# A one-layer language tower: expert products in split fp32r form, the last results on three engines, and two GpSimd tasks at other places

## What was changed

- For the rows 0 to 5 an expert result is the sum of six fp32r products instead of two fp32 ones: high by high, high by low and low by high, for each half of the hidden columns. GpSimd splits the expert weights once, in group 4; for every row ScalarE rounds the hidden values (`hidden_high`) and GpSimd takes the rest (`hidden_low`).
- Last results: of row 6 GpSimd keeps two and VectorE has two; of row 7 result 1 is scaled by ScalarE, in eight pieces, and summed by GpSimd (`scale_out`, `sum_scaled`). Four bias products of row 7 change their places. VectorE's scratch moves into `prob`.
- GpSimd's copy of the next row's values (`xa`) stands three groups later (row 0 as before), its gathers two groups earlier (rows 0 to 2 as before).

```diff
-    "gather": -18, ..., "xa": -9,
+    "gather": -20, ..., "xa": -6,
-MOVED = {("k1", 0): -2, ...
+MOVED = {("xa", 0): -3, ("gather", 0): 2, ("gather", 1): 2, ("gather", 2): 2, ("k1", 0): -2, ...
-ON_POOL = {B - 2: (0, 1, 2), B - 1: ()}
-ON_DVE = ((B - 2, 3), (B - 1, 0), (B - 1, 1), (B - 1, 2), (B - 1, 3))
+ON_POOL = {B - 2: (0, 1), B - 1: (1,)}
+ON_DVE = ((B - 2, 2), (B - 2, 3), (B - 1, 0), (B - 1, 2), (B - 1, 3))
...
+        def sum_scaled(pool):
+            pool.wait_ge(emptied["y1"], B)
...
+            GP.tensor_tensor(yc[:, 0:4, :], yb[:, 1, 0:4, :], yb[:, 1, 4:8, :], ALU.add).then_inc(mix_step, 1)
...
+            GP.tensor_tensor(yc[:, 0:2, :], yc[:, 0:2, :], yc[:, 2:4, :], ALU.add).then_inc(mix_step, 1)
...
+            GP.tensor_tensor(yc[:, 0, :], yc[:, 0, :], yc[:, 1, :], ALU.add).then_inc(mix_step, 1)
...
+            GP.tensor_tensor(res[1][:, 1, :], yc[:, 0, :], h1[(B - 1) % H1_BUFS][:, 1, :], ALU.add).then_inc(res_ready, 1)
+        def split_expert_weights(pool):
+            pool.wait_ge(late_loaded, LATE_ALL)
+            GP.tensor_copy(wd_hi[:, :, :], wd[:, :, :]).then_inc(wd_split, 1)
+            pool.wait_ge(wd_split, 1)
+            GP.tensor_tensor(wd_lo[:, :, :], wd[:, :, :], wd_hi[:, :, :].bitcast(FP32), ALU.subtract).then_inc(wd_split, 1)
+        def hidden_low(pool, b):
+            pool.wait_ge(hid_high, b + 1)
+            pool.wait_ge(gate_in, b + 1)
+            GP.tensor_tensor(hid_lo[:, :, :], hid[b % 2][:, :, :], hid_hi[:, :, :].bitcast(FP32), ALU.subtract).then_inc(hid_low, 1)
...
                 for b in due(s, "power0"):
                     inverse_std(pool, b, 0)
+                for b in due(s, "gate"):
+                    if b < B - 2:
+                        hidden_low(pool, b)
+                if s == 4:
+                    split_expert_weights(pool)
...
+        def hidden_high(act, b):
+            act.wait_ge(emptied["hid1"], b + 1)
+            at_least(act, filled["y3"], b)
+            AC.activation(hid_hi[:, :, :], hid[b % 2][:, :, :], ACT.Copy).then_inc(hid_high, 1)
+        def scale_out(act):
+            act.wait_ge(filled["y1"], B)
+            act.wait_ge(coef_ready, B)
+            act.wait_ge(res_ready, mixed_before(B - 2, 2))
+            for e in range(NE):
+                ins = AC.activation(yb[:, 1, e, :], bank("y1", B - 1)[:, e * C:(e + 1) * C], ACT.Copy, scale=coef[1][:, 1, e:e + 1])
+            ins.then_inc(emptied["y1"], 1)
...
                 for b in due(s, "gate"):
+                    if b < B - 2:
+                        hidden_high(act, b)
                     gate_weights(act, b)
+                if s == LAST - 1:
+                    scale_out(act)
...
-                        for j in range(J):
+                        for j in (0, 2, 3):
                             scale_experts(dve, b, j)
...
-                        scale_experts(dve, B - 2, J - 1)
+                        for j in (2, 3):
+                            scale_experts(dve, B - 2, j)
...
+        def split_experts(pe, b, j):
+            name = f"y{j}"
+            claim(pe, name, b)
+            if b == 0:
+                pe.wait_ge(wd_split, 2)
+            pe.wait_ge(hid_low, b + 1)
+            terms = [(m, h, w) for m in range(M) for h, w in ((hid_hi, wd_hi), (hid_hi, wd_lo), (hid_lo, wd_hi))]
+            for k, (m, h, w) in enumerate(terms):
+                last = PE.matmul(bank(name, b)[:, :], h[:, m, j * P:(j + 1) * P], w[:, m, :], start=(k == 0), stop=(k == len(terms) - 1))
+            last.then_inc(filled[name], 1)
...
         def experts(pe, b, j):
+            if b < B - 2:
+                split_experts(pe, b, j)
+                return
+            if b == B - 1 and j > 1:
+                expert_bias(pe, b, j)
             for m in range(M):
                 expert_part(pe, b, j, m)
...
                             for j in range(2):
                                 expert_bias(pe, B - 2, j)
+                            expert_bias(pe, B - 1, 0)
                         project_out(pe, b, 3, u)
...
                     if b == B - 1:
-                        expert_bias(pe, B - 1, 3)
                         expert_part(pe, B - 2, 3, 0)
...
                     if b == B - 2:
                         expert_bias(pe, b, 3)
-                        for j in range(3):
-                            expert_bias(pe, B - 1, j)
+                        expert_bias(pe, B - 1, 1)
```

More of the change, by code:

```diff
@@ L51 @@
 OTHERS = {
-    "gather": -18, "logits": -12, "alpha": -11, "blend": -11, "moments0": -10, "power0": -10, "normal0": -9, "xa": -9,
+    "gather": -20, "logits": -12, "alpha": -11, "blend": -11, "moments0": -10, "power0": -10, "normal0": -9, "xa": -6,
     "moments1": 10, "power1": 10, "normal1": 11, "route": 15, "out": 24}
@@ L58 @@
 WHEN = {**dict(BEFORE + BEHIND), **OTHERS}
-MOVED = {("k1", 0): -2, ("row1", 0): 1, ("parts1", 0): 1, ("shift1", 0): 1}
+MOVED = {("xa", 0): -3, ("gather", 0): 2, ("gather", 1): 2, ("gather", 2): 2, ("k1", 0): -2, ("row1", 0): 1, ("parts1", 0): 1, ("shift1", 0): 1}
 MOVED.update({(f"stackk{h}", 0): 2 - h for h in range(H)})
@@ L146, in lm_tower @@
         wd = sb("wd", [P, M, NE * C])
+        wd_hi = sb("wd_hi", [P, M, NE * C], FP32R)
+        wd_lo = sb("wd_lo", [P, M, NE * C], FP32R)
         rank = sb("rank", [P, NE])
@@ L185, in lm_tower @@
         hid = [sb(f"hid{n}", [P, M, T]) for n in range(2)]
+        hid_hi = sb("hid_hi", [P, M, T], FP32R)
+        hid_lo = sb("hid_lo", [P, M, T], FP32R)
         bias = sb("bias", [2 * BR, NE * C], FP32R)
@@ L198, in lm_tower @@
         yc = sb("yc", [P, NE, C])
-        yw = [sb(f"yw{n}", [P, NE, C]) for n in range(2)]
         ysum = sb("ysum", [P, J, C])
@@ L239, in lm_tower @@
         bias_ready = sem("bias_ready")
+        wd_split, hid_high, hid_low = sem("wd_split"), sem("hid_high"), sem("hid_low")
         link_sem = {name: sem(f"link_{name}") for name in LINKS}
@@ L392, in mix @@
         def mix(pool, b, j):
-            if j not in ON_POOL.get(b, range(J)):
+            if b == B - 1 or j not in ON_POOL.get(b, range(J)):
                 return
@@ L414, in mix @@
             GP.tensor_tensor(res[b % 2][:, j, :], yc[:, 0, :], h1[b % H1_BUFS][:, j, :], ALU.add).then_inc(res_ready, 1)
+        def sum_scaled(pool):
+            pool.wait_ge(emptied["y1"], B)
+            before = mixed_before(B - 1, 1)
+            k = 4 * before
+            pool.wait_ge(out_stored[1], 16 * (B // 2 - 1))
+            pool.wait_ge(res_ready, before)
+            GP.tensor_tensor(yc[:, 0:4, :], yb[:, 1, 0:4, :], yb[:, 1, 4:8, :], ALU.add).then_inc(mix_step, 1)
+            pool.wait_ge(mix_step, k + 1)
+            GP.tensor_tensor(yc[:, 0:2, :], yc[:, 0:2, :], yc[:, 2:4, :], ALU.add).then_inc(mix_step, 1)
+            pool.wait_ge(mix_step, k + 2)
+            GP.tensor_tensor(yc[:, 0, :], yc[:, 0, :], yc[:, 1, :], ALU.add).then_inc(mix_step, 1)
+            pool.wait_ge(mix_step, k + 3)
+            GP.tensor_tensor(res[1][:, 1, :], yc[:, 0, :], h1[(B - 1) % H1_BUFS][:, 1, :], ALU.add).then_inc(res_ready, 1)
[8 more added lines that the diff above has]
+            GP.tensor_tensor(hid_lo[:, :, :], hid[b % 2][:, :, :], hid_hi[:, :, :].bitcast(FP32), ALU.subtract).then_inc(hid_low, 1)
         @block.gpsimd
@@ L450, in _ @@
                     gather(pool, b)
+                if s == LAST - 1:
+                    sum_scaled(pool)
         AC = nc.scalar
@@ L785, in scale_experts @@
             dve.wait_ge(out_stored[b % 2], 16 * (b // 2))
-            yk = yw[k % 2]
+            yk = prob[:, k % 2, :].rearrange("p (e c) -> p e c", c=C)
             V.tensor_tensor(yk[:, :, :], bank(f"y{j}", b)[:, :].rearrange("p (e c) -> p e c", c=C),
@@ L915, in claim @@
                 pe.wait_ge(p_done, NT * B)
-                if b == B - 1 and name != "y0":
+                if b == B - 1 and name in ("y1", "y2"):
                     pe.wait_ge(emptied[f"y{int(name[1]) - 1}"], b)
+                if b == B - 1 and name == "y3":
+                    pe.wait_ge(tail_step, 1)
                 return
```

## The computation

```python
def ffn(x, W1, b1, Wg, bg, Wd, bd):          # x: 8 x 512 x 64, W1: 64 x 256, Wd: 8 x 256 x 64
    H = gelu(xf @ W1 + b1)
    probs = softmax(H @ Wg + bg)
    assign = argmax(probs)
    for e in range(8):
        y = H @ Wd[e] + bd[e]
        out = out + where((assign == e)[:, None], probs[:, e:e + 1] * y, 0.0)
    return out
h = tok(x); h = h + attn(layernorm(h)); h = h + ffn(layernorm(h))
```

## Where the time went without the edit

| | us |
|---|---|
| median of 3 runs | 464.36 (464.31 to 464.76) |
| the profiled execution, its own time | 464.41 |
| its span in the trace | 462.6 |
| TensorE (PE) busy | 439.1 (95%) |
| VectorE (DVE) busy | 330.5 (71%) |
| ScalarE (ACT) busy | 236.7 (51%) |
| GpSimd (POOL) busy | 194.6 (42%) |
| mean of one GpSimd product of 128 x 512 values (L406) | 1.046 |
| GpSimd's idle time ahead of the copy of the values (L374), ended by the context product | 46.3 |

### Profiler output for the unedited kernel

The page is one execution under the profiler, slowest core; times in us unless marked ns, Lnnn a source line. Parts: engine busy times, 40 slices in busy tenths (PEclk is TensorE's granted clock), DMA queues, the critical chain, the costliest instruction groups (busy, mean ns, idle before and its releaser), DMA issues.

```text
span 462.6 us, 7365 instructions
## 1 busy us (share of the span) xinstructions
PE 439.1 (95%) x2053; PEld 254.7 (55%) x2053; DVE 330.5 (71%) x901; ACT 236.7 (51%) x454; POOL 194.6 (42%) x278
## 2 busy tenths in 40 slices
PE   7788899999999999999999999999999899989994
PEld 6764465556645656565555555565554456444551
DVE  2587669786677778587777878687777667671647
ACT  1144555656645573457645573457544473457430
POOL 5384014431436424682437424772037314541471
PEclk9998999999999999999999999999999899999998
DMA  6153242432222224133223223132213222100000
GB/s 140 42 128 96 59 102 72 112 76 73 68 72 72 69 65 102 30 85 74 74 56 80 71 70 95 38 91 60 69 36 81 68 68 71 48 3 1 13 0 23
DMA packets 24532, 30.66 MB, mean 66 GB/s; under 512 B 9084, under 2 KB 11372, under 8 KB 24492
## 3 DMA queue, kind: packets, MB, share of 16 engines
q1 hardware_dynamic: 22668, 27.34, 23.5%
q0 software_dynamic: 1536, 2.46, 2.4%
q10 hardware_dynamic: 288, 0.39, 0.4%
HBM read 4.09 MB, written 1.05 MB: 11 GB/s over the span
## 4 chain that ended last, share of the span: by engine, by line
PE 73%; DVE 12%; issue 7%; POOL 4%; ACT 3%; DMA 0%; ACTq 0%; POOLq 0%; DVEq 0%
PE ctx_ps L957 24%; PE st_ps L946 10%; PE s_ps L934 10%; PE sh_ps L1063 8%; PE sh_ps L1033 6%; DVE neg_max L633 4%; PE sh_ps L1048 3%; PE sh_ps L988 3%; PE sh_ps L964 2%; PE sh_ps L992 2%; DVE sq L686 1%; PE sh_ps L993 1%; PE s_ps L1063 1%; DVE raw_q L700 1%; PE sh_ps L978 1%
## 5 line engine op out<-in xcount | busy, mean ns | idle before, releaser
L459 ACT ACTIVATE prob<-st_ps 128x512 f32<-128x512 f32 x256 | 138.5, 593 | 103.9 <-PE st_ps L946 101.4
L633 DVE TENSOR_REDUCE neg_max<-s_ps 128x1 f32<-128x512 f32 x256 | 165.4, 682 | 17.8 <-PE s_ps L934 17.5
L957 PE MATMUL ctx_ps<-prob,xa 128*64 128x512 f32 x512 | 126.2, 615 | 0.0
L934 PE MATMUL s_ps<-kst,qst 96*128 96x512 f32 x256 | 108.5, 465 | 2.1 <-DVE neg_max L633 1.8
L946 PE MATMUL st_ps<-qst,kst 98*128 98x512 f32 x256 | 83.3, 403 | 1.5 <-ACT prob L459 1.5
L382 POOL TENSOR_TENSOR zsum<-z 128x256 f32<-128x256 f32 x31 | 22.5, 725 | 111.0 <-DVE z L732 111.0
L957 PEld LDWEIGHTS ctx_ps<-prob,xa 128*64 128x64 f32 x512 | 31.6, 138 | 61.1 <-issue 43.0
L934 PEld LDWEIGHTS s_ps<-kst,qst 96*128 96x128 f32 x256 | 46.3, 190 | 25.5 <-DVE neg_max L633 10.8
L946 PEld LDWEIGHTS st_ps<-qst,kst 98*128 98x128 f32 x256 | 48.5, 191 | 15.9 <-ACT prob L459 4.7
L1063 PE MATMUL sh_ps<-wd,hid 128*128 128x512 f32 x96 | 46.9, 611 | 0.1
L368 POOL TENSOR_TENSOR rstd<-var,half 128x4 f32<-128x4 f32 x16 | 16.5, 1030 | 67.4 <-DVE var L678 67.4
(11 more groups left out here) (126 smaller groups left out, 522.1 us busy)
## 6 DMA issues: line engine op xcount, KB each, us to landing
qst<-raw_q SPq DMA_DIRECT2D x189, 64.0 KB, 2.0
kst<-raw_k SPq DMA_DIRECT2D x183, 64.0 KB, 2.0
out<-res SPq DMA_DIRECT2D x8, 128.0 KB, 1.7
qst<-shift_t SPq DMA_DIRECT2D x62, 4.0 KB
rows<-emb,idx POOLq DMA_INDIRECT x32, 2.9
wd<-WdT SPq DMA_DIRECT2D x1, 512.0 KB, 5.3
w_raw<-weights SPq DMA_DIRECT2D x2, 240.0 KB, 4.3
kst<-raw_k ACTq DMA_DIRECT2D x6, 64.0 KB, 2.1
```

The lines of the kernel that those rows point to most:

```text
L459: AC.activation(prob[:, t % P_BUFS, :], st_ps[t % ST_BANKS][:, :], ACT.Exp, scale=-1.0).then_inc(p_done, 1)
L633: V.tensor_reduce(neg_max[:, n:n + 1], s_ps[(NT * b + n) % S_BANKS][:, :], AX.X, ALU.min).then_inc(max_done, 1)
L934: PE.matmul(s_ps[k % S_BANKS][:, :], qst[b % 2][0:3 * R, h, c * P:(c + 1) * P], kst[b % 2][0:3 * R, h, :], start=True, stop=True).then_inc ...
L957: last = PE.matmul(ctx_ps[d * C:(d + 1) * C, :], xa[b % 2][:, c, :], prob[:, (2 * m + d) % P_BUFS, :], start=(c == 0), stop=(c == J - 1))
```

## Timing with the edit

Change in run time: -1.5%.

The changed kernel takes 457.35 us (456.86 to 460.37, 4 runs) against 464.56 for the kernel before in the same comparison: a ratio of 0.9848 (0.981 to 0.9885), 7.2 us less where 9.4 were forecast. The profiled execution took 456.86 us, with a span of 454.9.

What follows compares the result with a forecast made beforehand. The prediction took TensorE's own issue rate as the bound: 464.4 - 8.2 (split) + 0.7 (waits) - 1.9 (end) = 455.0 us, 8 times in 10 within 452.3 to 459.0.

Steps and rivals of the forecast that it cites:

- TensorE bounds the middle rows, and six fp32r products are cheaper than two fp32 ones: Middle rows: TensorE busy 53.73 of 54 us; an expert result takes 1.38 us instead of 1.72, 8.2 us over 24 results.
- I count no stall: Expert products: GpSimd's low half is ready near 178.2, before use at 180.06; only about 0.7 us of gain taken off.
- The later copy of the values frees GpSimd, not TensorE: GpSimd's copy of the next row's values, placed later: relieves GpSimd only; no gain for TensorE was put in the sum.
- The end, 1.9 us: Last results: VectorE hands one of four 1.93 us results to ScalarE and GpSimd; with bias products moved, about 1.9 us less.
- The 0.5 us ahead of the transposes: Kernel's end: fewer bias products stand ahead of the last transposes, saving about 0.5 us.

## Afterwards

### Why the prediction had the direction right and came out 2.4 us too fast

The main cause of the measured gain is the split: with the expert products alone put back to fp32 the kernel took 461.95 us instead of 457.35, so it brings 4.6 us. It was forecast at 8.2, and the difference is the main error, made up in part by a gain that was not forecast. (A row's four expert results are numbered 0 to 3; the context product is the one whose starts mark the groups.)

- **TensorE bounds the middle rows, and six fp32r products are cheaper than two fp32 ones: right.** Products start 0.23 to 0.34 us apart; result 2 saves 0.32 us a row and result 3 saves 0.27 in the rows 0 to 4, against 0.34 forecast. In row 5 the group with result 3 took 6.78 us before and after.
- **"I count no stall", with 0.7 us taken off: wrong, and this is the step that failed.** The argument looked at the operand alone, GpSimd's low half, which came 1.5 us ahead of its use (280.42 and 281.89). It left out the output bank. Results 0 and 1 share one, and VectorE emptied it behind its layer norm, ranking and routing. In the kernel before it was empty 0.09 us ahead of result 1, which started 5.06 us behind the context product. With result 0 shorter, but the copy of the values at its old place, result 1 still started 5.02 us behind it, and in the changed kernel 5.36, for the reason in the next point. So what result 0 saved became idle time in front of result 1 (in the changed kernel 2.4 us in five waits). The group with both results took 7.85 to 7.92 us before and 7.87 to 7.90 after. With the bank emptied ahead of the ranking it took 7.16 and the kernel 452.72 us. The 0.7 us taken off was for waits of this kind and too small: of the 7.5 us left, the split brought 4.6.
- **"The later copy of the values frees GpSimd, not TensorE": wrong, on both sides.** At its old place GpSimd's wait for the context product held up the sum of the heads, VectorE's moments behind it and, in the last row, TensorE's transposes. At the new place GpSimd adds the heads just when VectorE normalises, whose four pieces take 1.31 us, against 1.01 in the same row before and 0.97 with the copy put back; this delays result 1 by 0.3 us. With the copy alone put back the kernel took 458.70 us, 1.35 more, with overlapping intervals. In the profiles the two effects cancel in the middle rows, and the last row's three groups take 19.11 us against 16.02; 1.57 us of that is a fall of TensorE's clock behind a wait of 1.56 us.
- **The end, 1.9 us: a term of the sum mis-sized.** It brought 1.3. The two bias products in front of the last results were put at 0.46 us; with them the last row's results 1, 2 and 3 start 2.24 and 2.34 us apart, where a stream of such results has 1.72, so 1.1 more in all, and VectorE waits for the last two. The 0.5 us ahead of the transposes came as 0.4: the last ones start 12.01 us behind the last but one context product instead of 12.39.
- **The start: not in the sum.** The changed kernel's profile loses 1.29 us there, of which 1.1 is the clock: the same 24 products took 5.60 us instead of 4.50. TensorE had waited 1.07 and 0.78 us just before in both kernels, and the clock fell in one only. In the profiles of two variants of the changed kernel, with fp32 expert products and with the bank emptied first, the waits were the same and the products stayed 0.23 us apart, so this is no effect of the change that any run shows.

In the profile the middle gives 7.68 us: 5.34 from the split and 2.34 from the moved copy and gathers. The last row's three groups alone are 2.76 of it, 1.57 of that the clock, which fell there in the kernel before (36 products at a granted clock of 0.80 in 8.69 us, at 1.00 in 7.12); elsewhere the moves cost 0.4 more than they give. The profile gives 1.3 at the end and loses 1.29 at the start, 7.7 of span; the medians differ by 7.2. What the gathers' new place is worth by itself was not tried. Nor is it shown in how many executions the clock falls at the last row's transposes: it did in the profiles of both kernels with the early copy and in none of the three with the late one, but the other runs with the copy back had spans 2 us shorter than the profiled one, at a higher mean clock, and in that profile the clock also fell in the start.

### What to carry to other kernels

When a product becomes shorter, ask of the next product on that engine not only whether its operands are there but who empties the bank it writes, and what that engine does first. In the trace before, look how long the bank has been empty when the next product takes it: here 0.09 us, so a shorter product ahead could start it at most that much sooner, although no idle time showed. A start that keeps its distance from a mark when the work ahead of it shrinks (5.06 us, and 5.02 with result 0 shorter and the copy at its old place) is set by another engine. An operation that must free a bank belongs ahead of small work whose consumer has time, here the ranking and the routing.

### What the runs showed of the hardware

- The same waits may or may not cost TensorE its clock. After the waits of 1.07 and 0.78 us at the start the products began 0.43 us apart in one execution, with a mean clock of 0.70 over the stretch, and 0.23 apart in another whose waits were the same: the levels of 1.2 and 2.4 GHz.
- VectorE's pieces of the normalisation took 303 ns in the median and up to 653 when GpSimd was in an addition of its own; in the row shown the first of them started at 281.32 and took 645, with the addition running from 281.19 to 281.91. The Trainium skill, "SBUF — State Buffer", section "SBUF: two separate sides", says that the two engines share a pair of ports and that, where VectorE's instruction is of a kind that needs it, the one which starts first holds it for the whole of its instruction; the trace agrees, as the piece ends at 281.97, just behind GpSimd's addition.
- An fp32r product between fp32 ones cost more than its rate: the bias product, 0.23 us in a stream of its kind, cost 0.43 to the next start (445.87 to 446.30), and the four fp32 records behind it took 1.91 to the next one instead of 1.72.
